# Reading row numbers and return counts earlier on SyncE and ScalarE, in a graph layer with a mixture of experts

**Profile.** The page is one execution under the profiler, slowest core; times in us unless marked ns, Lnnn a source line. Parts: engine busy times, 40 slices in busy tenths (PEclk is TensorE's granted clock), DMA queues, the critical chain, the costliest instruction groups (busy, mean ns, idle before and its releaser), DMA issues.

```text
span 541.1 us, 12569 instructions
## 1 busy us (share of the span) xinstructions
PE 389.9 (72%) x3866; PEld 327.1 (60%) x3866; DVE 396.5 (73%) x912; ACT 268.1 (50%) x684; POOL 175.7 (32%) x213
## 2 busy tenths in 40 slices
PE   2255899645799999999999788620019999999800
PEld 1153787434599999999998678520017777777600
DVE  3999966599788888888836748879905555555585
ACT  0699059546555555555510088660007667666500
POOL 4145026560000000000000103777732888655610
PEclk9999579856799999999999955555557999999955
DMA  6910000028756855755586031224335666776589
GB/s 207 376 65 30 2 2 0 1 64 189 143 124 89 157 101 122 130 134 117 86 227 197 1 99 42 98 99 157 120 77 94 131 140 141 148 131 138 175 281 353
DMA packets 149143, 67.46 MB, mean 125 GB/s; under 512 B 122762, under 2 KB 145232, under 8 KB 148956
## 3 DMA queue, kind: packets, MB, share of 16 engines
q1 hardware_dynamic: 139292, 52.53, 41.2%
q0 software_dynamic: 5760, 14.14, 8.1%
q10 hardware_dynamic: 4032, 0.03, 0.6%
HBM read 21.18 MB, written 18.76 MB: 74 GB/s over the span
## 4 chain that ended last, share of the span: by engine, by line
PE 56%; DVE 15%; issue 8%; DMA 7%; POOL 4%; SPq 4%; ACT 4%; POOLq 0%; ACTq 0%; DVEq 0%
PE bank L1427 25%; PE bank L1540 8%; PE bank L1552 7%; PE bank L1445 5%; POOL dispatched_rows L701 4%; PE bank L1413 4%; DMA arena<-arena 3%; SPq L554 3%; PE bank L1381 3%; DVE second L940 2%; DVE X L1338 1%; PE bank L1403 1%; ACT arena L780 1%; DMA arena<-expert_rows 1%; DMA expert_rows<-arena 1%
## 5 line engine op out<-in xcount | busy, mean ns | idle before, releaser
L1427 PE MATMUL bank<-arena 128*128 128x256 f16 x1250 | 149.9, 274 | 2.5 <-DMA arena<-arena 2.5
L780 ACT ACTIVATE arena<-bank 128x400 f16<-128x400 f32 x200 | 88.2, 507 | 82.9 <-PE bank L1445 75.5
L1427 PEld LDWEIGHTS bank<-arena 128*128 128x128 f16 x1250 | 118.6, 98 | 15.7 <-issue 2.7
L1540 PE MATMUL bank<-arena 128*128 128x128 f16 x672 | 62.4, 230 | 37.5 <-DMA arena<-dispatched_rows 34.4
L1089 DVE SCALAR_TENSOR_TENSOR X<-bank,rsdown,X 128x256 f32<-128x256 f32 x125 | 58.1, 481 | 31.5 <-PE bank L1427 31.5
L1540 PEld LDWEIGHTS bank<-arena 128*128 x672 | 49.6, 100 | 50.5 <-issue 40.3
L710 POOL DMA_INDIRECT expert_rows<-arena x56 | 57.3, 1022 | 45.1 <-DVE arena L1301 34.7
L1445 PE MATMUL bank<-second,arena 128*128 128x100 f16 x800 | 57.6, 223 | 16.5 <-DVE second L1080 11.6
L1292 DVE SCALAR_TENSOR_TENSOR arena<-arena 128x256 f16<-128x256 f32 x56 | 27.9, 499 | 55.3 <-ACT arena L867 51.9
L701 POOL DMA_INDIRECT dispatched_rows<-arena x50 | 51.9, 1038 | 34.8 <-DVE arena L1133 20.2
L1445 PEld LDWEIGHTS bank<-second,arena 128*128 128x128 f16 x800 | 49.8, 106 | 21.8 <-ACT arena L780 10.7
(11 more groups left out here) (287 smaller groups left out, 520.3 us busy)
## 6 DMA issues: line engine op xcount, KB each, us to landing
arena<-in_L_ffn_w SPq DMA_DIRECT2D x16, 256.0 KB, 5.6
second<-in_L_ffn_w SPq DMA_DIRECT2D x16, 256.0 KB, 3.9
second<-expert_rows SPq DMA_DIRECT2D x5, 640.0 KB, 8.7
arena<-expert_rows SPq DMA_DIRECT2D x5, 640.0 KB, 7.1
X<-in_x SPq DMA_DIRECT2D x4, 768.0 KB
out<-X SPq DMA_DIRECT2D x4, 640.0 KB
dispatched_rows<-arena SPq DMA_DIRECT2D x9, 130.0 KB
arena<-in_L_ffn_b SPq DMA_DIRECT2D x1, 1024.0 KB, 5.3
```

Of the source, the lines that this page charges most:

```text
L780: act.activation(CNT[:, t % 2, :].rearrange("p (a d) -> p a d", a=NT)[:, :, g * SD:(g + 1) * SD], bank[g % CB][:, 0:NT * SD].rearrange("p ...
L1427: last = mm(half_slot(n), AT[:, d % (2 * BT), c * BT + q, :], H[:, s, d, :], start=(j == 0 and s == 0), stop=(j == BT - 1 and s == 1))
L1540: last = mm(bank[j % HB][:, f * P:(f + 1) * P], wparts[:, bass.ds(expert[j], 1), 0, sw, k * D + f * P:k * D + (f + 1) * P].rearrange("p e ...
```

**Starting point.**

| what | value |
|---|---|
| median of 3 runs | 542.68 us (541.19 to 543.19) |
| the profiled execution, its own time | 542.84 us |
| its span | 541.1 us |
| TensorE matmul busy | 389.9 us (72%) |
| VectorE busy | 396.5 us (73%) |
| ScalarE busy | 268.1 us (50%) |
| chain that ended last, TensorE's share | 56% |

**Reference program.**

```python
x = x + gnn(layernorm(x), W, edges)        # N = 3125 nodes, D = 256
tokens = layernorm(x)
probs = softmax(tokens @ router_w.T)       # 8 experts
rw, re = top_k(probs, 2); rw = rw / rw.sum(-1)
combine[n, re[n]] = rw[n]
out = tokens
for e in range(8):
    h = gelu(tokens @ w1[e] + b1[e])
    out = out + combine[:, e:e + 1] * (h @ w2[e] + b2[e])
return x + out
```

**Patch.** SyncE waits for the tile list, reads the row numbers of the first eight tiles and only then waits for the dispatched rows. ScalarE does its read of them ahead of its waits for the cleared and the dispatched rows. SyncE reads the seven counts of returned tiles ahead of the loads of the sixth group (g = 5, tiles 40 to 47) and no longer behind the last group.

```diff
             sp.wait_ge(s_zero, 16 * ZEROS)
 
+            sp.wait_ge(s_list, 1)
+            first_rows_at = expert_values(mybir.EngineType.SP, rowI, 0, NE * REG)
             for u in range(RB):
                 sp.wait_ge(s_disp[u], 16 * 2 * BT * len(range(u, NB, RB)))
-            sp.wait_ge(s_list, 1)
...
             for g in range(NGR):
-                at = expert_values(mybir.EngineType.SP, rowI, g, NE * REG)
+                at = expert_values(mybir.EngineType.SP, rowI, g, NE * REG) if g else first_rows_at
+                if g == NGR - 2:
+                    sp.wait_ge(s_lowlist, 1)
+                    returns = [sp.value_load(returnsI[0:1, u:u + 1], min_val=16, max_val=16 * (MT // YR)) for u in range(YR)]
                 for u in range(GT // 2):
                     load_rows(g * GT + u, at[u])
...
             planes = ybuf.rearrange("(t p k) d -> p t k d", p=P, k=2)
-            sp.wait_ge(s_lowlist, 1)
-            returns = [sp.value_load(returnsI[0:1, u:u + 1], min_val=16, max_val=16 * (MT // YR)) for u in range(YR)]
             for u in range(YR):
                 sp.wait_ge(s_ret[u], returns[u])
...
             act.wait_ge(s_list, 1)
+            rows_at = expert_values(mybir.EngineType.Activation, rowI, 0, NE * REG)
             act.wait_ge(s_zero, 16 * ZEROS)
             for u in range(RB):
                 act.wait_ge(s_disp[u], 16 * 2 * BT * len(range(u, NB, RB)))
-            rows_at = expert_values(mybir.EngineType.Activation, rowI, 0, NE * REG)
```

**Predicted.** TensorE was taken to bound the stretch from the first notes (422.12 us) to about 511 us. The sum was 542.7 - 0.55 (row numbers) + 2.5 (counts) - 1.0 (last return) = 543.6 us, range 541.3 to 546.0.

**After the run.** Change in run time: +1.1%.

| | before | after |
|---|---|---|
| median | 542.36 us (541.19 to 543.19, 4 runs) | 549.74 us (547.36 to 550.78, 4 runs) |
| ratio | | 1.0109, interval 1.0076 to 1.0141 |
| span of the profiled execution | 541.1 us | 549.0 us |
| VectorE busy | 396.5 us | 395.1 us |
| GpSimd busy | 175.7 us | 184.7 us |

The kernel is slower by about 1.1%, outside the predicted range. TensorE, VectorE and ScalarE do the same work in both (12,569 instructions in each trace); only GpSimd is busy for 9 us more.

What follows compares the result with a forecast made beforehand.

Steps and rivals of the forecast that it cites:

- The early reads of the row numbers take 0.55 us off the path: At the first row load: reading row numbers ahead of the wait saves about 0.55 us, which should reach TensorE's end.
- The reads of the counts cost 4.3 us in SyncE's queue, of which some 2.5 reach TensorE, at tile 44: Ahead of tile 40's load: seven reads delay SyncE by 4.3 us; TensorE stalls 2.2 to 3.4 us, near 2.5.
- The slack: At tile 44: its rows land at 485.9 to 487.1 us, TensorE wants them at 487.95, leaving 0.9 to 2.1 us.
- the slower case: Tile 44 and its group's notes both late, last return no shorter: 546.4 us; slower by over 0.5% was given 0.16.
- the sum had 1.9: At the end of TensorE's work: it would end about 1.9 us later than before.
- The loads of the lower experts' rows start 2.5 us earlier against TensorE's end and so shorten the last return by 1.0 us: At the kernel's end: these loads start some 2.5 us earlier against TensorE's end, taking 1.0 us off the last return.
- the forecast's competition with the loads: At the last return, 5.53 us before: the earlier loads of the lower experts' rows compete less with it, worth 1.0 us.
- At worst the whole 4.3 us comes to bear, 546.4 us: From tile 44 on: no delay swallowed, last return no shorter, 542.7 - 0.55 + 4.3 = 546.4 us; slower by over 0.5%: 0.16.

**Why the prediction was wrong.**

It gave 543.6 us, 541.3 to 546.0, and the kernel took 549.74 us. The main cause lies in the seven reads of the return counts that SyncE now does ahead of tile 40's load, and it works in two ways. They delay TensorE by some 3 us. And the returned rows of the lower experts, loaded at the same time as before, are now there when VectorE adds them, so that its 25 adds run without a gap and hold GpSimd's last DMA instruction for 8.40 us instead of 0.97.

- *The early reads of the row numbers take 0.55 us off the path.* The start came as forecast: the first load starts 0.16 us after the dispatched rows instead of 0.8. That the gain reaches the end is not shown. With this half alone the kernel took 542.46 us against 543.78 (ratio 0.997, 0.9931 to 1.0008), and in the changed kernel SyncE came to tile 40 some 0.5 us later than before, the reads of the counts left out.
- *The reads of the counts cost 4.3 us in SyncE's queue, of which some 2.5 reach TensorE, at tile 44.* The mechanism was right, the place was not, and the size was near the upper end of what was given (2.2 to 3.4 us). The slack was worked out for tile 44, though the reads stand ahead of tile 40. TensorE stood 1.62 us for tile 40 itself, whose load started only at 478.42 (473.75 before), and 1.80 us behind VectorE, which waited 3.34 us for the notes of that group; the notes were named only in the slower case. TensorE's last long run ended 3.5 us later than before, where the sum had 1.9; 0.7 us of that were there before tile 40. Two kernels in which VectorE's adds were held until GpSimd's last DMA instruction was through, and which differ only in where the counts are read, took 544.85 and 541.43 us, and TensorE ended at 513.10 and 510.10: some 3 us for this term instead of 2.5.
- *The loads of the lower experts' rows start 2.5 us earlier against TensorE's end and so shorten the last return by 1.0 us.* This is the step that failed, in its sign. The first half was true: the loads were issued at 507.05 as before, with TensorE's end 3.5 us later. But the last return grew from 5.53 to 9.52 us. With the rows there in time, VectorE's 25 adds ran unbroken from 516.35 to 526.33, and GpSimd's instruction, begun at 518.77, ended at 527.17; no packet moved from 522 to 527.5. In the kernel before, two waits of 0.44 and 0.37 us for those rows broke the adds, and GpSimd's instruction began in the first of them, at 515.20. Those idle times of VectorE looked like a cost, and they went along with a free way for GpSimd. The shorter return did show where nothing held it: from the start of GpSimd's last DMA instruction to SyncE's first load of the higher experts' rows, 5.7 us passed before, 5.2 with the adds held back in the changed kernel, and 3.7 with the adds held back and the lower rows loaded from 502.5 us. That fits the forecast's competition with the loads, which no run tested alone.
- *At worst the whole 4.3 us comes to bear, 546.4 us.* That case had no term for one engine holding another back.

The hold was shown apart from TensorE's delay. With the counts read in SyncE's idle time, TensorE ended 1 us earlier than before, and the instruction still lasted 8.41 us in an execution of 546.16 us; with VectorE's adds held until it was through, it lasted 0.97 us and the kernel took 541.43 us (539.39 to 542.41) against 546.58 (539.45 to 548.26). With the counts read there too and a single break after ten adds, the instruction ended 0.85 us after the tenth, and the kernel took 540.18 us. In the changed kernel, holding the adds back gave 544.85 us for 549.74.

The Trainium skill has this kind of wait in "SBUF — State Buffer", in the section "SBUF: two separate sides": DMAs that GpSimd issues need descriptors written by GpSimd, which it can't write while VectorE holds the SBUF ports that the two share, so that the DMA engines stand idle and the DMA looks blocked. The trace agrees in what is seen (zero packets for 5.5 us, an instruction that ends with the adds). The page ties the lock to a single VectorE instruction, and the hold here lasted over a run of some 19 instructions of 0.4 us each; on that the measurement decides. That it is this port was not shown: the runs show that the adds hold the instruction, not by which way.

What stays open is what decides whether a DMA instruction is caught. In the changed kernel the one begun at 517.26, 0.91 us into the adds, took only 1.21 us. With the early row numbers alone, the last one began 0.21 us behind a short gap and took 1.13 us, though the adds went on for 0.73 us after it. In the four traces where the last one began 2.42 us into adds without a gap, it was held each time. Yet three of ten executions with the counts read in SyncE's idle time took 542.85 us or less. Nor is it known whether the longer executions of the kernel before (up to 548.78 us) were such holds; the three kernels in which VectorE waits for that instruction had none such, the runs of each lying within 3.1 us of one another.

**What to carry to other kernels.**

A short read put between the loads of a queue without idle time costs its full length, less only the slack of what comes next, its notes as well as its data (here 4.2 us of reads cost some 3 us); put it where the queue waits anyway. When an engine or a load becomes earlier, look at which gaps close: a run of VectorE work on SBUF without a gap can hold back a DMA that GpSimd issues in it (8.4 us for 1.0 here). If the end of the kernel hangs on such a DMA, make VectorE wait for it, or break the run once; here the added wait made the kernel faster.

**What the runs showed of the hardware.**

- One indirect DMA instruction of GpSimd took 8.40, 8.40 and 8.41 us in three kernels where it fell under 25 adds in a row on VectorE (float32, 128x256, three operands in SBUF, 0.4 us each), and 0.97 to 1.13 us elsewhere. It ended 0.84 to 0.85 us behind the last add each time, and with a break after the tenth add it took 2.47 us and ended 0.85 us behind that one. In all four it began 2.42 us after the first add.
- The two instructions of this kind just before it, begun 0.37 us ahead of those adds and 0.91 us into them, took 0.97 and 1.21 us. One that began 0.21 us behind a gap of 0.16 us took 1.13 us under adds that ran on.
- A read of one count into a register of SyncE took 0.26 to 0.49 us, and 0.6 us with its register work: seven of them 4.2 us (474.22 to 478.42). Eight row numbers read in one step took 0.53 us.
